# Gated retention: the gate's SiLU from tanh(g/2) in one two-operand instruction

**Trace summary.** One profiled execution on the slowest core, in us unless ns is written; L12 is line 12 of the kernel. 1 busy time (PEld: TensorE's weight loads), 2 busy tenths in 40 slices (PEclk: granted clock), 3 DMA queues, 4 the chain that ended last, 5 costly groups with the idle time before them and its releaser, 6 DMA issues. The chain is left out here.

```text
span 2439.6 us, 54300 instructions
## 1 busy us (share of the span) xinstructions
PE 2228.2 (91%) x20297; PEld 1517.8 (62%) x20392; DVE 1570.2 (64%) x3365; ACT 1121.4 (46%) x2397; POOL 886.8 (36%) x1263
## 2 busy tenths in 40 slices
PE   8989999999999997989999999999999699759996
PEld 6656666666666664556666666566666577636664
DVE  2368888788878884746667666666766477652222
ACT  3333333333333331156666666666666277712221
POOL 2111111111111100036666666665665367632442
PEclk9999999999999998989999999999999699959998
DMA  4200000000000001300000000000000022232330
GB/s 147 72 2 2 0 0 0 0 0 0 0 0 0 0 1 50 97 14 0 0 0 0 0 0 0 0 0 0 0 0 1 1 69 89 96 106 91 104 107 24
DMA packets 53289, 65.35 MB, mean 27 GB/s; under 512 B 6257, under 2 KB 46150, under 8 KB 53240
## 3 DMA queue, kind: packets, MB, share of 16 engines
q1 hardware_dynamic: 50168, 56.60, 7.3%
q0 software_dynamic: 3072, 8.07, 1.0%
HBM read 44.01 MB, written 20.97 MB: 27 GB/s over the span
## 5 line engine op out<-in xcount | busy, mean ns | idle before, releaser
L392 PE MATMUL B_ps_s<-B_xk,B_xT 128*32 128x308 f32 x4096 | 278.1, 423 | 9.1 <-DVE B_xk L658 9.1
L1556 DVE TENSOR_TENSOR D_att<-D_ps_s,D_dexp 128x1024 f32<-128x1024 f32 x128 | 154.6, 1208 | 131.2 <-PE D_ps_s L1225 73.3
L413 PE MATMUL B_ps_m<-B_wo,B_oT 128*128 128x256 f32 x1024 | 235.3, 386 | 2.1 <-ACT B_oT L551 2.1
L1126 POOL TENSOR_SCALAR_AFFINE_SELECT D_att<-D_att 128x1024 f32<-128x1024 f32 x128 | 139.9, 1093 | 250.3 <-DVE D_att L1556 250.3
L392 PEld LDWEIGHTS B_ps_s<-B_xk,B_xT 128*32 128x32 f32 x4096 | 129.7, 109 | 142.1 <-issue 13.1
L413 PEld LDWEIGHTS B_ps_m<-B_wo,B_oT 128*128 128x128 f32 x1024 | 192.2, 191 | 39.6 <-issue 12.8
L519 ACT ACTIVATE B_prob<-B_prob 128x616 f32<-128x616 f32 x128 | 92.9, 726 | 241.9 <-DVE B_prob L630 241.9
L308 POOL TENSOR_TENSOR B_veps<-B_mv,eps 128x2 f32<-128x2 f32 x32 | 6.2, 195 | 508.7 <-DVE B_mv L612 508.7
L1134 POOL TENSOR_TENSOR D_orms<-D_oms,D_half 128x32 f32<-128x32 f32 x32 | 174.0, 5436 | 2.7
L1225 PE MATMUL D_ps_s<-D_q2T,D_kT 32*128 32x256 f32 x1024 | 147.7, 404 | 3.7 <-DVE D_att L1556 3.7
L628 DVE TENSOR_REDUCE B_mx<-B_ps_s 128x8 f32<-128x616 f32 x128 | 100.1, 782 | 64.0 <-PE B_ps_s L392 64.0
(11 more groups left out here) (317 smaller groups left out, 4942.8 us busy)
## 6 DMA issues: line engine op xcount, KB each, us to landing
res<-in_x SPq DMA_DIRECT2D x16, 512.0 KB, 3.5
x_d<-res SPq DMA_DIRECT2D x8, 1024.0 KB, 4.5
wi<-in_L_ffn_wi SPq DMA_DIRECT2D x8, 1024.0 KB, 5.0
wo<-in_L_ffn_wo SPq DMA_DIRECT2D x8, 1024.0 KB, 7.5
out<-E_fin SPq DMA_DIRECT2D x7, 1024.0 KB, 7.1
C_wgu<-in_L_ffn_gate_up SPq DMA_DIRECT2D x8, 512.0 KB, 3.6
C_wdn<-in_L_ffn_down_proj SPq DMA_DIRECT2D x8, 256.0 KB, 2.8
B_wqT<-in_L_xattn_WqT SPq DMA_DIRECT2D x1, 1024.0 KB, 11.0
```

The source lines that it names most:

```text
L392: last = nc.tensor.matmul(ps_s[u % 2][q * G:(q + 1) * G, g, 0:HQ * S], xT[:, par, k, (2 * u + g) * G:(2 * u + g + 1) * G], xk[:, par, k].r ...
L413: last = nc.tensor.matmul(ps_m[:, bank, 0:D], oT[:, m, t * P:(t + 1) * P], wo[:, m], start=m == 0, stop=m == MT - 1)
L1126: nc.gpsimd.affine_select(out=att[:, n % 2], in_=att[:, n % 2], compare_op=ALU.is_ge, fill=0.0, base=0, pattern=[[0, HT], [1, P]], channel ...
L1556: nc.vector.tensor_tensor(att[:, n % 2].rearrange("p h i -> p (h i)"), ps_s[:].rearrange("p a n -> p (a n)"), dexp[:, n % 2], ALU.mult).th ...
```

**Old kernel.**

| What | Value |
| --- | --- |
| Time, median of 3 runs | 2440.24 us (2439.1 to 2442.52) |
| Profiled execution, its own time | 2441.61 us |
| Its span | 2439.6 us |
| PE busy | 2228.2 us (91%) |
| DVE busy | 1570.2 us (64%) |
| ACT busy | 1121.4 us (46%) |
| POOL busy | 886.8 us (36%) |
| Mean granted TensorE clock | 0.965 |

**Task.**

```
q = rmsnorm(x @ Wq);  k = rmsnorm(x @ Wk);  v = rmsnorm(x @ Wv)
g = x @ Wg
gt = log_sigmoid(x @ Wgt) / 16
o = chunk_gate_retention(q, k, v, gt, 64)     # per head
o = rmsnorm(o)                                # per head
o = silu(g) * o                               # silu(g) = g / (1 + exp(-g))
return o @ Wo
```

**Modification.** The gate is silu(g) = g * (1 + tanh(g/2)) / 2. ScalarE computes tanh(g/2) in place of exp(-g), at the same place in its order. On VectorE `silu_inverse` (add 1, reciprocal) and the product in `silu_gate` go; `silu_twice`, at the place where `silu_gate` stood, forms (tanh + 1) * g in one instruction with two tensor operands, twice the gate. The first instruction of `gated_out` becomes one of the same kind and multiplies by 0.5 along with D_orms. The semaphore `sg_step` goes; the wait for ScalarE's gate function moves from `silu_inverse` to `silu_twice`.

```
-            def gate_exp(b):
-                nc.scalar.activation(eg[:], g_raw[:], ACT.Exp, scale=-1.0).then_inc(eg_ready, 1)
+            def gate_tanh(b):
+                nc.scalar.activation(eg[:], g_raw[:], ACT.Tanh, scale=0.5).then_inc(eg_ready, 1)
...
-                gate_exp(b)
+                gate_tanh(b)
...
-                nc.vector.tensor_tensor(y[:].rearrange("p t (h d) -> p (t h) d", d=HD),
-                                        o_raw[:].rearrange("p t (h d) -> p (t h) d", d=HD),
-                                        orms[:].rearrange("p t h -> p (t h)").unsqueeze(2).to_broadcast([P, NT * H, HD]),
-                                        ALU.mult).then_inc(y_step, 1)
+                nc.vector.scalar_tensor_tensor(y[:].rearrange("p t (h d) -> p (t h) d", d=HD),
+                                               o_raw[:].rearrange("p t (h d) -> p (t h) d", d=HD), 0.5,
+                                               orms[:].rearrange("p t h -> p (t h)").unsqueeze(2).to_broadcast([P, NT * H, HD]),
+                                               ALU.mult, ALU.mult).then_inc(y_step, 1)
...
-            def silu_inverse(b):
+            def silu_twice(b):
                 dve.wait_ge(eg_ready, b + 1)
-                nc.vector.tensor_scalar(eg[:], eg[:], 1.0, None, ALU.add).then_inc(sg_step, 1)
-                dve.wait_ge(sg_step, b * 2 + 1)
-                nc.vector.reciprocal(eg[:], eg[:]).then_inc(sg_step, 1)
-
-            def silu_gate(b):
-                dve.wait_ge(sg_step, b * 2 + 2)
-                nc.vector.tensor_tensor(sg[:], g_raw[:], eg[:], ALU.mult).then_inc(sg_ready, 1)
+                nc.vector.scalar_tensor_tensor(sg[:], eg[:], 1.0, g_raw[:], ALU.add, ALU.mult).then_inc(sg_ready, 1)
...
-                silu_inverse(b)
                 attend(b, 1)
...
-                silu_gate(b)
+                silu_twice(b)
```

More of the change, by code:

```diff
@@ L1062, in gated_retention @@
             sem, "z_step z_ready ld_ready f_step f_ready qk_ready v_ready att_raw state_ready oss_ready".split())
-        y_step, y_ready, sg_step, sg_ready, res_ready = map(sem, "y_step y_ready sg_step sg_ready res_ready".split())
+        y_step, y_ready, sg_ready, res_ready = map(sem, "y_step y_ready sg_ready res_ready".split())
         msq_ready, rms_ready, kqd_ready, att_ready, oms_ready, orms_ready = map(
```

**Forecast.** TensorE was taken as the bound, busy 735.2 of 777 us; 29 x 0.33 = 9.6 plus 0.2 made 9.8 us less, 2430.4 us (chance 0.60), own range 2426 to 2435, 8 in 10 within 2419 to 2441.

**Outcome.** Run time went down by 0.55%.

The changed kernel takes 2427.73 us (median of 5 runs, 2426.57 to 2427.99), beside 2441.21 us for the kernel before in the same comparison: a ratio of 0.9945, 95% interval 0.9934 to 0.9957, or 13.5 us less. The forecast was 2430.4 us, 9.8 us less. Its profiled run took 2427.68 us with a span of 2425.3, 14.3 less than the span before.

The account below looks back on a forecast made before the run.

Parts of the forecast that it names:

- The path: Looped body: the late reciprocal delays D_za, small Exp, third exponential, q and k scaling, then the fourth attention product TensorE needs.
- The advance: Looped body: small Exp moves from 1527.89 to 1527.08, right behind ScalarE's copy, 0.79 us earlier.
- The slack: Fourth attention product: of the 0.79 us advance only 0.33 to 0.34 come through, leaving 0.45 us to spare.
- The tail's 0.33: Body's end, fourth products to transposes of qd: 5.66 us becomes 5.33, as in body 30, 0.33 a body.
- The mis-sized term: 29 x 0.33: The 29 looped bodies each gain 0.33 us from an earlier fourth attention product: 9.6 us in all.
- The bound between 0.25 and 0.45 us a body: Range of the gain in a looped body, used with body 31's ends for the forecast's 2426 to 2435 us.
- Body 31: Last body: TensorE's 3.67 us wait for the second attention product goes, GpSimd's mask then limits: 0.2 us, ends 0 and 0.6.
- Tanh, the 0.5, the fused product: Gate instructions: Tanh as long as Exp, multiply by 0.5 and new product 0.69 us each as the old forms; nothing gained or lost.
- The 41.8 us of idle time on TensorE: Looped bodies 1 to 29: 777 - 735.2 us, 1.44 a body, the most the change could give.
- A: Rival: something else is late by as much, so the advance misses the fourth attention product; 2438 us, chance 0.18.
- B: Rival: TensorE's three waits at a body's end (kd, D_att, D_state) all go, 0.81 us a body; 2417 us, chance 0.12.
- C: Rival: tanh brings two more ScalarE table loads of 1.28 us a body, making it slower; 2455 us, chance 0.10.

Follow-up runs that it names:

- Run 4: Kernel before with only the reciprocal left out (Exp, sum and separate product stay; gate not the SiLU): 2428.29 us, ratio 0.9943.
- run 2: Changed kernel plus a spare-tile sum and reciprocal behind the wait for ScalarE's gate function, ahead of the second attention product: 2438.75 us, ratio 0.9993.
- run 1: Changed kernel plus one spare-tile reciprocal a body where VectorE idles for GpSimd, ahead of the q and k scaling: 2426.61 us, ratio 0.9936.
- run 3: Changed kernel plus one spare-tile reciprocal ahead of the second attention product, without sum or wait for ScalarE: 2427.33 us, ratio 0.9939.
- run 10: Changed kernel plus one spare-tile reciprocal ahead of the second attention product, behind the wait for ScalarE, without sum: 2426.38 us, ratio 0.9938.
- run 9: Kernel before with ScalarE's copy of the transposed y moved ahead of its border decay: 2442.06 us, ratio 1.0.
- run 6: Changed kernel with Exp of -g in place of tanh of g/2 (gate not the SiLU): 2426.88 us.
- run 7: Changed kernel with GpSimd's decayed q ahead of the fourth mask, no longer waiting for the state's update: 2412.68 us, ratio 0.9885 to before.
- run 8: Changed kernel with the early decayed q, plus TensorE's last transposes of q and k ahead of the fourth values product: 2397.95 us, ratio 0.9829.

**Why the prediction was right, and where a term was off.**

- *The path.* The reciprocal reached TensorE through D_za, the small Exp, the third exponential, the q and k scaling and the fourth attention product. Run 4, which takes out the reciprocal alone, has the whole gain, and run 2, which puts it back with its sum, loses it; runs 1, 3 and 10 show that only the lateness it causes counts.
- *The advance.* The small Exp was to move right behind ScalarE's copy; it starts at 1519.52, in the tail of the copy that began at 1519.03. From the copy's start that is 0.49 us in place of 1.41, 0.92 sooner where 0.79 was counted, to the copy's end. The slack was given as 0.45 us; run 10, whose small Exp starts 0.47 later after the second products than the changed kernel's (1520.93 - 1516.88 against 1519.52 - 1515.94), used it up.
- *The tail's 0.33.* From the fourth products to the transposes of qd: 5.33 us forecast, 5.33 measured.
- *The mis-sized term: 29 x 0.33, measured 29 x 0.42.* The step that failed is "The residual add needs the output projection, which ends at about 1537.6, where the fourth products start": it left TensorE's projection where it stood. All of ScalarE's queue moves with the small Exp, the copy of y too, on which the projection waits; the fourth products come 0.08 us earlier (run 9), and then the tail ends that much earlier. With it VectorE was late by 0.42 us, not 0.34: the forecast measured its lateness against fourth products that were late themselves. It makes 12.3 - 9.6 = 2.7 of the 3.7 us by which the gain exceeds the forecast's 9.8. The bound between 0.25 and 0.45 us a body held.
- *Body 31.* TensorE's wait for the second attention product went, and the next one, for the mask behind the power, is 4.10 us in its place. From the second products, the transposes of y start 0.21 us earlier (9.64 to 9.43), as counted. From the last gate function to the next stage it is 0.8 us, though, since 0.6 came from the clock, for which the forecast had no term: in both kernels TensorE falls to the lower of its two levels (0.50 over the transposes of y) behind its long wait, and over the output projection the granted clock is 0.95 in place of 0.74, from its start to the next products 1.97 us, not 2.53. That is luck.

```profile
1889.75 0.64 PE L1237 MATMUL D_ps_oT<-D_att,D_v 128*32 128x128 f32 x16 [4.10 <-POOL D_att L1126]
```

- *Tanh, the 0.5, the fused product: nothing.* Right, by runs 4 and 6.
- *A bound that was too wide.* The 41.8 us of idle time on TensorE came from a row with 6005 matmuls; the weight loads of that row are 6091, and the matmuls of these bodies are 6091 in all other traces but those of runs 9 and 10 (6004). Run 2, whose body is as long as before's, has all of them and shows 776.29 - 747.13 = 29.2 us. Records were missing, and what they hide looks like idle time.
- *The rivals.* A fell: the advance arrived at the fourth attention product. C fell: no load. B named too much for this change, since two of the three waits stayed; runs 7 and 8, which remove those two, show that they were real time, 0.91 us a body where their rows say 0.56.

**What to carry to other kernels.**

Where one engine is nearly always busy, a long instruction on another is worth what it makes late, measured at the wait that ends last, not its duration: 3.78 us a body off VectorE gave 0.42, and 3.35 us put back in a gap cost nothing. A body of the same kernel that lacks one step (here body 30) is an experiment already made, and it gave the size of the tail to 0.01 us. When a queue moves, ask for everything in it: the term missed here was a copy that nobody had been seen waiting for.

**What the runs showed that was not expected.**

A wait of TensorE can cost more than the idle time on its matmul row. The two at a body's end show 0.29 and 0.27 us, and without them a body is 0.91 us shorter (runs 7 and 8). Part of the difference can be read: the row counts from the end of the group ahead, but a group that waits for nothing starts before that end. In run 7 the transposes of qd start 0.49 us after a group of 0.66, 0.17 before it ends; so the step shrank by 0.29 + 0.17 = 0.46. The gap behind the transposes, 0.48 us to the next exponents in place of 0.22, is another part; what fills that gap was not tried by itself.

What a run gives is also not the worth of the wait that it was meant to remove: of run 8's 0.37 us only 0.19 came in the stretch of that wait; the rest undid a new wait that run 7 had made.
